# Row maxima of a head pair: one turning matmul of eight columns and two transfers into the stack

### Which function is being tuned?

```python
q = jnp.einsum('bsd,dhk->bshk', x, Wq) + bq          # k, v alike
scores = jnp.einsum('bqhk,bshk->bhqs', q, k) * scale
attn = jax.nn.softmax(scores, axis=-1)
ctx = jnp.einsum('bhqs,bshk->bqhk', attn, v)
...
x = x + _L0_attn_ref(_layernorm(x), ...)             # 64 head pairs: 8 batches x 8 pairs
x = x + _L0_ffn_ref(_layernorm(x), ...)              # routed experts, silu(x Wg) * (x Wu) Wd
```

### What does the change do?

The maxima of the four query tiles and two heads are written as eight adjacent columns of one `negmax` tile, head by head. One matmul turns them into eight rows of 128. ScalarE copies these eight rows to `negmax_rows`, and two DMA transfers issued by ScalarE, one for each head, lay four rows of 128 as one row of 512 at partition K of the stack. The score matmul contracts over K + 1 rows, and row K of the K2 part is the scale alone. TensorE waits for the transfers (`max_stacked`) where it waited for the copy.

```diff
-        negmax = f16(take(QT * P // 2)).rearrange("p (t c) -> p t c", t=QT)
+        negmax = f16(take(P // 2))
+        negmax_rows = f16(take(P // 2))
...
-                    step(nc.scalar.activation(stack[K:K + 2, r, h, K2, :], row_scale[K:K + 2, :], ACT.Copy,
-                                              scale=ident[K:K + 2, K + h:K + h + 1]))
+                    step(nc.scalar.activation(stack[K:K + 1, r, h, K2, :], row_scale[K:K + 1, :], ACT.Copy))
...
-                            nc.scalar.activation(negmax[:, :, K:K + 2], rmax[:, (u + 1) % 2, :, :], ACT.Copy,
+                            nc.scalar.activation(negmax[:, 0:2 * QT].rearrange("p (h t) -> p t h", h=2),
+                                                 rmax[:, (u + 1) % 2, :, :], ACT.Copy,
                                                  bias=EXP_SHIFT / ROW_SCALE, scale=-1.0 / ROW_SCALE).then_inc(negmax_done, 1)
...
                             act.wait_ge(maxrow_ps, p + 1 + 1)
-                            nc.scalar.activation(stack[K:K + 2, (u + 1) % 4, :, Q2, :],
-                                                 ps_turn[K:K + 2, :].unsqueeze(1).broadcast_to([2, 2, S]),
+                            wait(act, max_stacked[u % 2], 32 * (p // 2 + 1) if isinstance(p, int)
+                                 else batch * (HP // 2 * 32) + 32 * (u // 2 + 1))
+                            nc.scalar.activation(negmax_rows[0:2 * QT, :], ps_turn[0:2 * QT, 0:P],
                                                  ACT.Copy).then_inc(maxrow, 1)
                         exponential(4)
+                        if valid(p, 1):
+                            act.wait_ge(maxrow, p + 1 + 1)
+                            for h in range(2):
+                                act.dma_start(stack[K:K + 1, (u + 1) % 4, h, Q2, :].rearrange("o (t q) -> o t q", t=QT),
+                                              negmax_rows[h * QT:(h + 1) * QT, :]).then_inc(max_stacked[(u + 1) % 2], 16)
...
                     if j == 0:
-                        pe.wait_ge(maxrow, p + 1)
+                        pe.wait_ge(max_stacked[u % 2], 32 * (p // 2 + 1))
...
-                    mm(o, st[0:K + 2, K2, ks], st[0:K + 2, Q2, :], False, True).then_inc(scores_t, 1)
+                    mm(o, st[0:K + 1, K2, ks], st[0:K + 1, Q2, :], False, True).then_inc(scores_t, 1)
...
-                            for k in range(QT):
-                                last = mm(ps_turn[:, k * P:(k + 1) * P], negmax[:, k, :], ident16, True, True)
-                            last.then_inc(maxrow_ps, 1)
+                            mm(ps_turn[:, 0:P], negmax, ident16, True, True).then_inc(maxrow_ps, 1)
```

More of the change, by code:

```diff
@@ L242, in layer @@
         maxrow = sem("maxrow")
+        max_stacked = [sem("max_stacked0"), sem("max_stacked1")]
         scores_t = sem("scores_t")
```

### Where does the old version spend its time?

One profiled execution on the slowest core, in us unless ns is written; L12 is line 12 of the kernel. 1 busy time (PEld: TensorE's weight loads), 2 busy tenths in 40 slices (PEclk: granted clock), 3 DMA queues, 4 the chain that ended last, 5 costly groups with the idle time before them and its releaser, 6 DMA issues. The chain is left out here.

```text
span 1253.1 us, 33481 instructions
## 1 busy us (share of the span) xinstructions
PE 1220.3 (97%) x12473; PEld 684.5 (55%) x12473; DVE 1065.1 (85%) x1967; ACT 885.5 (71%) x1586; POOL 992.1 (79%) x1218
## 2 busy tenths in 40 slices
PE   3999999999999999999999999999999999999998
PEld 0466666666666666666666644444444444444443
DVE  6789888888888998989999788787888878787875
ACT  4788877777777778787777666666667676667554
POOL 2788888888888999988888586868786877777665
PEclk7899999999999999999999999999999999999999
DMA  7455565665654655654565254444444444444442
GB/s 185 103 105 110 99 116 106 111 110 113 107 113 107 123 109 116 109 115 109 110 114 109 69 145 127 142 140 140 139 144 134 142 136 141 137 131 136 139 143 85
DMA packets 186863, 152.60 MB, mean 122 GB/s; under 512 B 104721, under 2 KB 143953, under 8 KB 186705
## 3 DMA queue, kind: packets, MB, share of 16 engines
q1 hardware_dynamic: 186704, 150.50, 50.6%
HBM read 80.16 MB, written 3.15 MB: 66 GB/s over the span
## 5 line engine op out<-in xcount | busy, mean ns | idle before, releaser
L1179 PE MATMUL bank<-arena 128*128 128x65 f16 (+2 forms) x12344 | 1210.0, 263 | 19.8 <-DVE arena L1059 7.1
L1179 PEld LDWEIGHTS bank<-arena 128*128 128x128 f16 (+1 forms) x12344 | 669.7, 98 | 547.5 <-issue 88.2
L570 POOL TENSOR_TENSOR arena<-arena 128x512 f16<-128x512 f32 x504 | 538.1, 1094 | 81.7 <-ACT arena L723 81.4
L608 POOL TENSOR_TENSOR arena<-arena 128x256 f16<-128x256 f32 x528 | 342.4, 676 | 131.8 <-ACT arena L784 126.8
L723 ACT ACTIVATE arena<-bank 128x512 f32<-128x512 f32 x512 | 291.7, 595 | 120.8 <-PE bank L1179 104.0
L1050 DVE TENSOR_REDUCE arena<-bank 128x2 f32<-128x1024 f32 x256 | 311.5, 1218 | 43.3 <-PE bank L1179 43.2
L784 ACT ACTIVATE arena<-arena 128x512 f16<-128x512 f32 x264 | 164.7, 624 | 96.8 <-DVE arena L1144 95.2
L1144 DVE TENSOR_TENSOR arena<-arena,bank 128x512 f32<-128x512 f32 x264 | 181.6, 688 | 59.1 <-ACT bank L779 36.2
L1136 DVE TENSOR_TENSOR arena<-arena,bank 128x512 f32<-128x512 f32 x256 | 173.8, 679 | 26.8 <-PE bank L1179 24.1
L779 ACT ACTIVATE bank<-bank 128x512 f32<-128x512 f32 x264 | 153.3, 581 | 56.7 <-PE bank L1179 56.2
L1059 DVE SCALAR_TENSOR_TENSOR arena<-bank,arena 128x512 f16<-128x512 f32 x128 | 95.3, 744 | 18.9 <-ACT arena L713 18.7
(11 more groups left out here) (106 smaller groups left out, 369.2 us busy)
## 6 DMA issues: line engine op xcount, KB each, us to landing
arena<-coef_rows SPq DMA_DIRECT2D x512, 128.0 KB, 2.9
arena<-arena SPq DMA_DIRECT2D x256, 128.0 KB, 2.4
arena<-arena SPq DMA_DIRECT2D x64, 256.0 KB, 3.1
arena<-in_L_attn_x SPq DMA_DIRECT2D x9, 256.0 KB, 3.5
arena<-in_L_ffn_Wg SPq DMA_DIRECT2D x32, 64.0 KB, 2.3
arena<-in_L_ffn_Wu SPq DMA_DIRECT2D x32, 64.0 KB, 2.2
arena<-in_L_ffn_Wd SPq DMA_DIRECT2D x32, 64.0 KB, 2.2
arena<-arena SPq DMA_TRANSPOSE x128, 3.4
```

Of the source, the lines that this page charges most:

```text
L570: last = pool.tensor_tensor(num_lo[:, u % 2, s, h, :], num[:, u % 2, s, h, :], num_hi[:, u % 2, s, h, :, 1], ALU.subtract)
L608: last = pool.tensor_tensor(hid_lo[:, r, at], hid[:, r, at], hid_hi[:, r, at], ALU.subtract)
L1179: return nc.tensor.matmul(out_, lhsT, rhs, start=start, stop=stop, skip_group_check=True)
```

### How fast was the old version?

| | |
|---|---|
| time, median of 3 runs | 1254.53 us (1254.5 to 1254.82) |
| span of the profiled execution | 1253.1 us |
| TensorE busy | 1220.3 us (97%) |
| VectorE busy | 1065.1 us (85%) |
| GpSimd busy | 992.1 us (79%) |
| ScalarE busy | 885.5 us (71%) |
| last start of the copy L748 (the last pair's) | 699.6 us |

### What happened to the run time?

The edit hardly moved the run time (+0.33%).

| | before | after |
|---|---|---|
| time, median (7 runs each) | 1254.51 us (1254.44 to 1255.84) | 1259.09 us (1257.9 to 1259.32) |
| ratio, 95% interval | | 1.0033 (1.0024 to 1.0042) |
| span of the profiled execution | 1253.1 us | 1257.5 us |
| TensorE busy | 1220.3 us | 1213.2 us |
| ScalarE busy | 885.5 us | 834.8 us |

The account below looks back on a forecast made before the run. The prediction took TensorE to bound attention: three matmuls fewer save 0.16 us a pair, over some 57 pairs 9.2 us, with transfers landing in time and ScalarE's idle time absorbing the issues. Forecast 1245.5 us, range 1242 to 1270.

Parts of the forecast that it names:

- TensorE sets the time in attention: Attention, 300 to 500 us: TensorE busy 199.81 of 200 us; three fewer 128-column matmuls save 0.16 us a pair, 9.2 us.
- The transfers land half a microsecond to a whole one ahead of the score matmul: New maxima transfers: expected to land about 408.5 or 409, before the next pair's first score matmuls from about 409.5.
- ScalarE's 1.21 us of idle time before the next pair's first exponential should absorb the issues: ScalarE at the end of a pair: 1.21 us idle should absorb the two added DMA issues if they are short.
- ScalarE gives up a copy of 1.02 us for a short one: ScalarE, each pair: the 1.02 us copy of the turned maxima becomes one of about 0.2 us.
- Strongest way to the slow side: Attention pairs: transfers land, or issues hold ScalarE, about 0.5 us too late; pair 10.87 us, kernel about 1274; slower: 0.3.

### Why was the prediction wrong?

The main cause of the measured 0.33% is the time that ScalarE spends on issuing two transfers: about 0.6 us each, 1.19 us a pair beside an exponential of 0.60 us. That holds ScalarE idle for 0.70 us, the last exponential of the pair ends late, and the next pair's first score matmul waits for it. From pair 12 on it costs 0.20 to 0.22 us a pair, more than the 0.13 to 0.14 us that the removed matmuls give there. Shown both ways: with the two issues moved to SyncE, and nothing else, the changed kernel took 1247.28 us instead of about 1259; with two idle issues added on ScalarE (and the waits that keep them in order) the old kernel took 1268.28 instead of 1254.4.

- *TensorE sets the time in attention, and three matmuls of 128 columns fewer give 0.16 us a pair, 9.2 us in all.* (The sum is off by 0.2: 1254.5 less 9.2 is 1245.3, and the forecast was 1245.5.) Right for the usual pair, which fell from 10.54 us to 10.37 or 10.39 without the issues on ScalarE. Over the 51 pairs from pair 12 on it was 0.13 us a pair, 6.8 us. That one transfer issued by ScalarE and one by SyncE gave 1245.46 us, 8.9 less than before and almost the forecast time, is in part luck: 1.8 us of it stand ahead of pair 12.
- *The transfers land half a microsecond to a whole one ahead of the score matmul.* Right, with more room than forecast: they were issued beside the fifth exponential and not behind it, the last packet came at 410.38 us, and the matmul started at 411.88. With the same transfers laid where nobody reads or waits for them the time was no better, 1260.4 us. (In the kernel before, the matmul started at 409.36, 0.70 us ahead of the exponential and not 0.45; the room was still there.) The exception is the first pair, where TensorE waited 1.59 us for its transfers.
- *ScalarE's 1.21 us of idle time before the next pair's first exponential should absorb the issues, if they are short.* This step failed, in both of its terms. The issues were given no duration; they take 0.6 us each. And of the 1.21 us only 0.38 were slack. The other 0.83 us are the way from the end of the last exponential through the first score matmuls to the first exponential, and are still there when ScalarE is what all wait for (0.83 us in the kernel after, where the kernel before had 1.21; 0.78 in the old one with issues added, where it had 1.15). SyncE's stack loads in the trace before would have priced the issues. The timeline of SyncE there:

```profile
405.86 0.61 SPq L434 DMA_DIRECT2D arena<-arena  x1
406.51 0.60 SPq L435 DMA_DIRECT2D arena<-arena  x1
407.16 0.60 SPq L436 DMA_DIRECT2D arena<-arena  x1
```

  Two of 0.6 us, less the 0.6 us of the exponential beside them, are 0.6 us against 0.38 of slack: by this estimate 0.2 us a pair are lost, and no gain is left.
- *ScalarE gives up a copy of 1.02 us for a short one.* True (0.27 us), and worth nothing at that place: the fifth exponential behind it waits for TensorE (0.90 us idle), so the time won lies ahead of a wait, while the issues were put behind it.
- *Strongest way to the slow side: the transfers late, or the issues holding ScalarE up, by 0.5 us a pair, 1274 us.* The second half named the cause. Its size was 0.20 to 0.22 us a pair, offset by the matmuls; with the issues priced as above the sum gives a small loss (0.2 us against 0.16) and not a gain.

Of the 4.4 us between the profiled spans, 1.93 stand already at the first exponential of all, behind the wait of 1.59 us for the first pair's transfers. The 12 pairs from there win back 0.97, the next 16, where ScalarE runs its loop, lose 1.31 (10.62 against 10.54 us a pair), and the pairs from there to the last lose 2.33, 0.03 in the usual pair and 0.2 to 0.7 in each of four others. The experts take 0.2 less. Why the pairs of the loop and these four lose more was not tried.

The Trainium skill says in "DMA: Bandwidth & Descriptors", section "Issuing engines are not separate DMA queues", that issuing from several engines only saves the issuing sequencer's time, "which is usually small relative to the DMA itself". The first half agrees with this case: SyncE's issue took the time off ScalarE, with 1247.28 us for about 1259. For these 1 KB transfers the issue was not small: 0.6 us, against some 1.9 us from the second issue's start to its last packet.

### What carries over to other kernels?

Price a DMA issue on a computing engine as an instruction of that engine, by the issues already in the trace, and see what stands behind it in the queue: what outlasts the work beside it delays everything after. Split the idle time before an instruction into slack and hand-over before spending it; a wait that ends by a chain through another engine need not shrink to zero (0.83 of 1.21 us stayed here). An engine with less busy time (ScalarE lost 51 us here) can become the one that all wait for.

### What did the runs show of the hardware?

An issue on ScalarE's queue takes about 0.6 us for four rows of 256 bytes, and one on SyncE's queue 0.60 us for 128 KB: at these sizes the length of the issue did not follow the bytes. The issue ran beside an exponential that ScalarE had already begun (both at 407.86 us), but the next activation started only behind the last issue (409.16, against 407.86 + 1.19 = 409.05). The Trainium skill, "Perfetto Trace Analysis", section "What 'DMA-bound' means", says that such a window on the issuing engine's track is descriptor generation, not data movement; the trace agrees in so far as the second transfer's last packet, at 410.38 us, came 1.3 us after the window had closed.
